# VectorE's list in a turn reordered, and a new order of the steps of the first two images, in a two-layer attention kernel

**Profiler page.** The page is one execution under the profiler, slowest core; times in us unless marked ns, Lnnn a source line. Parts: engine busy times, 40 slices in busy tenths (PEclk is TensorE's granted clock), DMA queues, the critical chain, the costliest instruction groups (busy, mean ns, idle before and its releaser), DMA issues.

```text
span 835.3 us, 9682 instructions
## 1 busy us (share of the span) xinstructions
PE 785.2 (94%) x3756; PEld 639.7 (77%) x3756; DVE 555.3 (66%) x789; ACT 471.0 (56%) x609; POOL 158.1 (19%) x139
## 2 busy tenths in 40 slices
PE   5688899999999989999999999999999999999998
PEld 4567677887787867887788777887678788888786
DVE  5564576878667685676857777586865756375665
ACT  3774763658645575455755566545765457444343
POOL 3600014112110331003310033100421024103300
PEclk9999999999999999999999999999999999999999
DMA  7000001001100011000200011000100001000101
GB/s 226 0 1 1 1 1 50 1 1 52 50 1 1 1 58 44 1 1 1 100 2 1 1 48 53 2 1 1 50 1 1 2 1 50 1 1 1 50 1 51
DMA packets 10365, 18.98 MB, mean 23 GB/s; under 512 B 2128, under 2 KB 3920, under 8 KB 10320
## 3 DMA queue, kind: packets, MB, share of 16 engines
q1 hardware_dynamic: 10320, 18.36, 6.3%
HBM read 9.97 MB, written 8.39 MB: 22 GB/s over the span
## 4 chain that ended last, share of the span: by engine, by line
PE 68%; DVE 20%; ACT 8%; issue 3%; DMA 1%; SPq 0%; ACTq 0%; DVEq 0%
PE ring L515 21%; PE ring L517 20%; PE ring L516 20%; PE ring L525 3%; DVE pt_lo L937 2%; ACT prob L734 2%; DVE neg_raw L922 2%; DVE x_lo L852 2%; DVE bn L980 2%; PE ring L535 2%; DVE h_lo L860 2%; DVE res L973 2%; DVE neg_max L920 2%; ACT ring L755 1%; DVE pt_lo L940 1%
## 5 line engine op out<-in xcount | busy, mean ns | idle before, releaser
L515 PE MATMUL ring<-pt_hi,v_hi 128*128 128x512 f32 x512 | 203.5, 398 | 3.0 <-issue 2.0
L517 PE MATMUL ring<-pt_hi,v_lo 128*128 128x512 f32 x512 | 201.3, 393 | 0.0
L516 PE MATMUL ring<-pt_lo,v_hi 128*128 128x512 f32 x512 | 201.1, 393 | 0.0
L734 ACT ACTIVATE prob<-ring,neg_max 128x1024 f32<-128x1024 f32 x64 | 71.5, 1118 | 178.3 <-DVE neg_max L923 178.3
L922 DVE TENSOR_REDUCE neg_raw<-ring 128x1 f32<-128x1024 f32 x64 | 77.9, 1217 | 88.1 <-PE ring L517 88.1
L457 POOL TENSOR_TENSOR v_lo<-v_f,v_hi 128x512 fp32r<-128x512 f32 x32 | 42.9, 1341 | 431.4 <-ACT v_hi L772 431.4
L515 PEld LDWEIGHTS ring<-pt_hi,v_hi 128*128 128x128 f32 x512 | 96.6, 189 | 26.4 <-issue 5.9
L517 PEld LDWEIGHTS ring<-pt_hi,v_lo 128*128 128x128 f32 x512 | 96.6, 189 | 21.0
L516 PEld LDWEIGHTS ring<-pt_lo,v_hi 128*128 128x128 f32 x512 | 96.7, 189 | 18.3
L515 PE MATMUL ring<-h_hi,query_hi 128*128 128x512 f32 x256 | 100.9, 394 | 4.9 <-DVE spread L958 4.6
L937 DVE TENSOR_TENSOR pt_lo<-prob,pt_hi 128x1024 fp32r<-128x1024 f32 x64 | 83.3, 1302 | 31.6 <-ACT pt_hi L745 31.3
(11 more groups left out here) (117 smaller groups left out, 1222.6 us busy)
## 6 DMA issues: line engine op xcount, KB each, us to landing
out_y<-res SPq DMA_DIRECT2D x32, 256.0 KB, 2.1
x_in<-in_x SPq DMA_DIRECT2D x7, 1024.0 KB, 4.8
x_in<-in_x SPq DMA_DIRECT2D x2, 512.0 KB, 5.2
h_f<-in_wv_t SPq DMA_DIRECT2D x1, 256.0 KB, 5.2
res<-in_wq SPq DMA_DIRECT2D x1, 256.0 KB, 6.5
res<-in_wk SPq DMA_DIRECT2D x1, 256.0 KB, 6.8
res<-in_wv SPq DMA_DIRECT2D x1, 256.0 KB, 7.2
res<-in_wp_t SPq DMA_DIRECT2D x1, 256.0 KB, 7.0
```

What stands on the lines that cost most here:

```text
L515: mm(out, w_hi, m_hi, start=first, stop=False)
L516: mm(out, w_hi, m_lo, start=False, stop=False)
L517: return mm(out, w_lo, m_hi, start=False, stop=last)
L734: activation(prob[:, p % PROBS], ring[:, slot], ACT.Exp, bias=neg_max[:, k % 2:k % 2 + 1], accum_out=row_sum[:, k % 2:k % 2 + 1]).then_inc ...
```

**Timings so far.**

| | before |
|---|---|
| median of 3 runs | 841.65 us (836.8 to 841.92) |
| profiled execution | 837.13 us, span 835.3 us |
| PE (TensorE) busy | 785.2 us, 94% |
| PEld (weight load) busy | 639.7 us, 77% |
| DVE (VectorE) busy | 555.3 us, 66% |
| ACT (ScalarE) busy | 471.0 us, 56% |
| POOL (GpSimd) busy | 158.1 us, 19% |
| chain that ended last, by engine | PE 68%, DVE 20%, ACT 8%, issue 3%, DMA 1% |

**Reference program.**

```python
# x: 8 images x 256 channels x 1024 positions, float32. Two attention layers, image by image.
def layer0(x, Wq, bq, Wk, bk, Wv, bv, gamma):      # Wq, Wk: 32 x 256; Wv: 256 x 256
    q = einsum('oc,bcn->bno', Wq, xf) + bq
    k = einsum('oc,bcn->bon', Wk, xf) + bk[None, :, None]
    v = einsum('oc,bcn->bon', Wv, xf) + bv[None, :, None]
    attn = softmax(einsum('bnc,bcm->bnm', q, k), axis=-1)
    return gamma[0] * einsum('bcj,bij->bci', v, attn) + x

def layer1(x, norm_w, norm_b, q_w, q_b, k_w, k_b, v_w, v_b, proj_w, proj_b):   # 256 x 256
    h_ = group_norm(x, norm_w, norm_b)              # 32 groups, over 8 channels x 1024 positions
    q = einsum('oc,bcn->bon', q_w, h_) + q_b[None, :, None]     # k and v alike
    attn = softmax(einsum('bct,bcs->bts', q, k) / sqrt(256), axis=-1)
    out = einsum('bcs,bst->bct', v, attn)
    return x + einsum('oc,bcn->bon', proj_w, out) + proj_b[None, :, None]
```

**Change tried.** Norm products of images 1 to 6 are both guests of the value tile 3 of the next image (before: of tiles 2 and 3), the second of them after the step's values; the norm product is read ahead of the value tiles of a step. The statistics are taken in two halves in two steps. The low part of x is made in halves, at the end of one step and in the middle of the next. First image: scores are made in a row with the weight products between them, value tiles 2 and 3 and the projections of image 1 come after them; VectorE takes the weight products, GpSimd splits value tiles 0 and 1 out of a copy in v1_f, image 1's x is split into h_hi and h_lo, and GpSimd makes x_hi of image 2. The second image's projections, statistics, norm products and scores come a step earlier. Functions ahead of those shown are as in the kernel above.

```diff
-PLACE = {("qk", 1, 0): 0, ("qk", 1, 1): 3}
+PLACE = {("qk", 1, 0): 2, ("value0", 0, 2): 3, ("bias", 0, 0): 0}
 PLACE.update({("weights", 0, m): 3 for m in range(4)})
+PLACE.update({("keys", 0, k): 0 for k in range(3, TILES)})
+PLACE.update({("scores", 1, k): 1 for k in range(7)})
+PLACE.update({("value0", 1, m): m // 2 for m in range(3)})
 PLACE.update({("value1", IMAGES - 1, m): m for m in (2, 3)})
 PLACE.update({("value1", 0, 0): 2, ("value1", 0, 1): 3, ("value1", 0, 2): 2, ("scores", 2, 5): 3,
               ("value1", 0, 3): 2})
 
 
-HOST = {("norm", 0, 0): ("qk", 2, 1), ("norm", 0, 1): ("value0", 2, 0)}
-HOST.update({("norm", i, m): ("value0", i + 1, 2 + m) for i in range(1, IMAGES - 1) for m in range(2)})
-GUEST = {host: guest for guest, host in HOST.items()}
-
-
-H_LO_HALVES = (0, IMAGES - 1)
+HOST = {("qk", 1, 1): ("qk", 1, 0), ("value0", 0, 3): ("value0", 0, 2),
+        ("norm", 0, 0): ("qk", 2, 1), ("norm", 0, 1): ("value0", 2, 0)}
+HOST.update({("norm", i, m): ("value0", i + 1, 3) for i in range(1, IMAGES - 1) for m in range(2)})
+GUESTS = {}
+for _guest, _host in HOST.items():
+    GUESTS.setdefault(_host, []).append(_guest)
+
+
+H_LO_HALVES = (IMAGES - 1,)
 
 
...
@@ -71,41 +77,33 @@
 
 def first_image():
 
-    steps = [Step(slots=(0, 1, 2, 3)) for _ in range(2)]
-    steps += [Step(slots=(0, 1, 2)), Step()]
-    steps[0].sides = tiles("qk", 0, (0, 1)) + tiles("value0", 0, (0, 1))
-    steps[1].late = tiles("scores", 0, (0, 1, 2)) + tiles("value0", 0, (2,))
-    steps[1].late += tiles("scores", 0, (3,)) + tiles("value0", 0, (3,)) + tiles("scores", 0, (4,))
-    for m, k in enumerate((5, 6, 7)):
-        steps[2].late += tiles("weights", 0, (m,)) + tiles("scores", 0, (k,))
-    steps[2].log = steps[2].shifts = 0
-    steps[2].late += tiles("weights", 0, (3,))
-    steps[2].take_weights = True
-    steps[3].sides = tiles("qk", 1, (0,))
-    steps[3].late = tiles("shift", 0, (0,))
-    for k in range(TILES + 2):
-        step = Step(("keys", 0, k) if k < TILES else None, (0, 0, k - 2) if k >= 2 else None, 1)
-        if k == 0:
-            step.sides = tiles("qk", 1, (1,))
-        if k == 2:
-            step.late = tiles("scores", 1, (0,))
-        if 3 <= k <= 5:
-            step.early = tiles("scores", 1, (k - 2,))
-        if 6 <= k <= 8:
-            step.early = tiles("scores", 1, (k - 1,))
-        if k in (4, 6):
-            step.sides = tiles("value0", 1, (k // 2 - 2,))
-        steps.append(step)
-    steps[4 + 5].sides = tiles("bias", 0, (0,))
-    steps[4 + 5].late = tiles("scores", 1, (4,))
-    steps[4 + 8].early_log = 1
-    steps[4 + 8].sides = tiles("value0", 1, (2,))
-    steps[4 + 8].late = tiles("shift", 1, (0,))
-    steps[4 + 9].sides = tiles("keys", 1, (0,))
-    steps[4 + 9].late = tiles("value0", 1, (3,))
-    steps.append(Step(("keys", 1, 1)))
-    steps[-1].split_x = 2
-    return steps
+    start, scores, opening = Step(slots=(0, 1, 2, 3)), Step(slots=(0, 1, 2)), Step()
+    start.sides = tiles("qk", 0, (0, 1)) + tiles("value0", 0, (0, 1))
+    scores.late = tiles("scores", 0, (0, 1, 2))
+    for m in range(4):
+        scores.late += tiles("weights", 0, (m,)) + tiles("scores", 0, (3 + m,))
+    scores.late += tiles("scores", 0, (7,))
+    scores.take_weights = True
+    opening.opening = True
+    opening.sides = tiles("qk", 1, (0, 1)) + tiles("value0", 0, (2,))
+    opening.late = tiles("shift", 0, (0,))
+    steps = [Step(("keys", 0, k), (0, 0, k - 2) if k >= 2 else None) for k in range(TILES)]
+    steps[0].sides = tiles("value0", 0, (3,))
+    steps[0].rest = True
+    steps[1].late = tiles("scores", 1, (0,))
+    for k in range(1, 6):
+        steps[k + 2].early = tiles("scores", 1, (k,))
+    steps[4].sides = tiles("value0", 1, (0,))
+    steps[5].sides = tiles("bias", 0, (0,))
+    steps[6].sides = tiles("value0", 1, (1,))
+    steps[5].x_lo_end, steps[6].x_lo_end = (2, 0), (2, 1)
+    s8, s9, s10 = Step(None, (0, 0, 6)), Step(None, (0, 0, 7)), Step(("keys", 1, 1))
+    s8.early = tiles("scores", 1, (6, 7))
+    s8.early_log = 1
+    s8.late = tiles("value0", 1, (2,))
+    s9.sides = tiles("shift", 1, (0,))
+    s9.late = tiles("keys", 1, (0,))
+    return [start, scores, opening] + steps + [s8, s9, s10]
 
 
...
@@ -113,33 +111,35 @@
     steps = [Step(("keys", 1, k), (0, 1, k - 2), 1) for k in range(2, TILES)]
     steps += [Step(None, (0, 1, 6)), Step(None, (0, 1, 7)), Step()]
     s2, s3, s4, s5, s6, s7, e8, e9, e10 = steps
-    s3.split_x_lo = 2
-    s4.statistics = 0
-    s4.sides = tiles("qk", 2, (0,))
-    s5.sides = tiles("qk", 2, (1,)) + tiles("norm", 0, (0,))
-    s6.early = tiles("scores", 2, (0,))
-    s6.sides = tiles("value0", 2, (0,)) + tiles("norm", 0, (1,))
-    s7.hidden = s7.hidden_lo = 0
-    s7.early = tiles("scores", 2, (1,))
-    s7.sides = tiles("value0", 2, (1,))
+    s2.banks_first = 0
+    s2.sides = tiles("value0", 1, (3,))
+    s2.statistics = (0, 0), (0, 1)
+    s3.sides = tiles("qk", 2, (0,))
+    s4.sides = tiles("qk", 2, (1,)) + tiles("norm", 0, (0,))
+    s5.early = tiles("scores", 2, (0,))
+    s5.sides = tiles("value0", 2, (0,)) + tiles("norm", 0, (1,))
+    s6.early = tiles("scores", 2, (1,))
+    s6.sides = tiles("value0", 2, (1,))
+    s6.hidden = s7.hidden_lo = 0
+    s7.early = tiles("scores", 2, (2,))
     e8.banks_first = 4
     e8.sides = tiles("query", 0, (0,))
-    e8.late = tiles("scores", 2, (2,))
+    e8.late = tiles("scores", 2, (3,))
     e9.banks_first = 4
     e9.sides = tiles("query", 0, (1,))
-    e9.late = tiles("scores", 2, (3,))
     e10.sides = tiles("value1", 0, (0,)) + tiles("scores", 2, (4,)) + tiles("value1", 0, (1,))
     ones = [Step(("logits", 0, k), (1, 0, k - 2) if k >= 2 else None) for k in range(TILES)]
     ones[0].late = tiles("value1", 0, (2,)) + tiles("scores", 2, (5,))
     ones[1].late = tiles("value1", 0, (3,))
-    ones[2].statistics = 1
+    ones[2].statistics, ones[3].statistics = ((1, 0),), ((1, 1),)
     ones[3].late = tiles("scores", 2, (6,))
-    ones[4].sides = tiles("value0", 2, (2,)) + tiles("norm", 1, (0,))
+    ones[4].sides = tiles("value0", 2, (2,))
     ones[4].late = tiles("scores", 2, (7,))
     ones[4].log = ones[5].shifts = 2
-    ones[5].sides = tiles("value0", 2, (3,)) + tiles("norm", 1, (1,))
+    ones[5].sides = tiles("value0", 2, (3,)) + tiles("norm", 1, (0,))
+    ones[5].late = tiles("norm", 1, (1,))
     ones[6].sides = tiles("shift", 2, (0,))
-    ones[5].split_x = ones[6].split_x_lo = 3
+    ones[5].split_x, ones[5].x_lo_end, ones[6].x_lo_mid = 3, (3, 0), (3, 1)
     return steps + ones
 
...
@@ -184,11 +184,11 @@
         for m, s in ((2, 8), (3, 9)):
             steps[s].late = tiles("value1", i - 1, (m,))
     if has(i):
-        steps[11].statistics = i
-        for m, s in enumerate((12, 13)):
-            steps[s].sides += tiles("norm", i, (m,))
+        steps[11].statistics, steps[12].statistics = ((i, 0),), ((i, 1),)
+        steps[13].sides += tiles("norm", i, (0,))
+        steps[13].late += tiles("norm", i, (1,))
     if has(i + 2):
-        steps[13].split_x, steps[14].split_x_lo = i + 2, i + 2
+        steps[13].split_x, steps[13].x_lo_end, steps[14].x_lo_mid = i + 2, (i + 2, 0), (i + 2, 1)
     return steps
 
...
@@ -214,7 +214,7 @@
                 BEFORE[_layer, _image, _slot] = _last.get(_slot)
                 _last[_slot] = ("phase", PHASE_NO[_layer, _image], _slot)
         if _k == TILES - 1:
-            if _layer == 0 and STEPS[_n + 1].tile:
+            if _layer == 0 and _image >= 2:
                 STEPS[_n + 1].evacuate = (_layer, _image)
             else:
...
@@ -467,6 +473,15 @@
                 G.tensor_copy(ident_r[:], ident_s[:]).then_inc(S["small_ready"], 1)
                 link(G.tensor_scalar(gbv[:], bv0_s[:], gamma_s[:], None, ALU.mult))
 
+            def first_values0():
+
+                for m in range(2):
+                    two = slice(2 * m, 2 * m + 2)
+                    pool.wait_ge(S["value0_taken"], m + 1)
+                    link(G.tensor_copy(v0_hi[:, two], v1_f[:, m]))
+                    G.tensor_tensor(v0_lo[:, two], v1_f[:, m], v0_hi[:, two].bitcast(F32),
+                                    ALU.subtract).then_inc(S["value0_first"], 1)
+
             def bias_rows():
                 pool.wait_ge(S["weights_loaded"], 16 * 11)
                 for rows, b in ((bv_rows, bv_s), (bq_rows, bq_s)):
...
@@ -485,12 +500,18 @@
             G.memset(unit[:], 1.0).then_inc(S["ones_ready"], 1)
             pool.wait_ge(S["ones_ready"], 3)
             small_things()
+            first_values0()
+            first_split_x()
+            bias_rows()
             pool.wait_ge(S["x0_loaded"], 16)
             pool.wait_ge(x_loaded[0], x_loads(0))
             residual0(0)
-            first_split_x()
-            bias_rows()
             split_weights()
+            pool.wait_ge(x_loaded[0], x_loads(2))
+            pool.wait_ge(S["ring_ready"], RING_NO["value0", 0, 3] + 1)
+            for half in range(HALVES):
```

(211 more changed lines are left out.)

2 lines of the change are left out of this document (1 added, 1 removed).

**Estimate beforehand.** TensorE was taken to bound the kernel, busy 785.2 of 835.3 us. Steady turns 5 - 1, opening 3 + 3.4 - 1, in all 9.4 us off 841.65, gave 832 us, range 824 to 840.

**Outcome.** Run time went down by 3.6%.

| | before | after |
|---|---|---|
| median | 841.29 us (836.8 to 841.92, 4 runs) | 809.36 us (808.19 to 811.66, 4 runs) |
| profiled execution, span | 837.13, 835.3 us | 809.52, 807.7 us |
| PE busy, and not busy | 785.2, 50.1 us | 778.9, 28.8 us |

The ratio of the times is 0.9635, 95% interval 0.9595 to 0.9675. The two traces are 27.6 us apart. The medians are 31.9 apart; the other 4 us belong to executions of the kernel before that were longer than its profiled one, and no trace here shows them. They go with the clock granted to TensorE: the profiled execution had a mean of 0.994 of full speed, while twelve later executions of the kernel before, of 839.3 to 841.7 us, had 0.983 to 0.989. The kernel after had 0.992 to 0.994.

What follows compares the result with a forecast made beforehand.

Steps and rivals of the forecast that it cites:

- TensorE bounds the kernel, and only idle time can be won: Whole kernel: TensorE is busy 785.2 of 835.3 us and its products stay, so the change can win idle time only.
- The waits for q at the start of a turn: Steady turns: the wait for q stems from the turn's start, where the list is unchanged; left in, no gain counted.
- Moving halves of x_lo and splitting the statistics: Steady turns: takes nothing off VectorE and may delay a tile elsewhere; 1 us given back.
- The norm product's wait: Steady turns: logits tiles no longer wait for VectorE's norm product read; about 0.9 us in some six turns, 5 us won.
- The opening: Until 210 us: 3 us of row-sum waits and 3.4 of x_lo's second wait and mean_var won, 1 back for new waits.
- The strongest way to the other side: VectorE's longer list delays probabilities, 1 us in each of six turns, 12 in the opening; about 860 us, no separate chance.
- The prediction's sum for the steady turns: Steady turns: 5 us from the norm product's wait less 1 us for moving x_lo halves and splitting the statistics.

**Why the prediction was wrong: a wait that begins in the turn before.**

The prediction said 832 us, range 824 to 840; the kernel took 809.4.

- **TensorE bounds the kernel, and only idle time can be won: right in the main.** Its time outside busy fell from 50.1 to 28.8 us of the span, 21.3 of the 27.6 us between the profiled executions. The other 6.3 us are listed as busy time, and most of them seem to go with the waits, as the product behind a wait is listed with 0.47 us instead of 0.39: per 100 us in the steady turns the time outside busy was 3.5 us before and 0.5 after, and a turn became 3.8 us shorter. The remaining 4 of the 31.9 us between the medians go with a granted clock that was lower in most executions of the kernel before (0.983 to 0.989 of full speed, after 0.992 to 0.994); the prediction had no term for it.
- **The waits for q at the start of a turn were left in, because "the list is unchanged" there: this is the step that failed. The waits arose at the end of the turn before, in the block of x_lo that the change moved. This move is the main cause of the measured outcome: it alone is worth 9.7 us of the 31.9, and in the steady turns 2.6 us of the 3.8 that each lost.** VectorE made both halves of x_lo there in 3.45 us, so the maximum of the last logits tile began 2.7 us after TensorE had ended it (387.13 against 384.47), and the delay passed unchanged through exponential, probabilities and copies to q. TensorE then waited for prob (0.6), q (1.3) and q again (0.7) in each turn. With x_lo alone put back as it was, a turn took 98.5 us instead of 95.9 and the kernel 819.1 instead of 809.4.
- **Moving halves of x_lo and splitting the statistics "takes nothing off VectorE and may delay a tile elsewhere", 1 us back: wrong sign for both.** The work of x_lo indeed stays, but its place counts. Made whole ahead of the value tile, where VectorE had stood idle for 1.69 us, it costs nothing either: 810.1 us, turns of 95.9. So the split in halves is not what brought the gain. Up to 1.1 of the 2.7 us of delay may be due to GpSimd, which worked beside the pair at the old place (see the last section).
- **The norm product's wait goes, 5 us: right for the wait, but it takes two of the moves.** With norm products and statistics both put back the wait was there again (4.7 us in five turns), a turn was 1.2 us longer and the kernel took 814.7. With the statistics alone in one piece again, the same logits tile waited 0.5 us for a value tile's low part, and a turn was 0.8 us longer. The prediction saw no use in splitting the statistics.
- **The opening, 6.4 us won and 1 given back, 5.4 in all: right in kind, too small.** With all steady parts put back the new order of the first two images was worth 10.2 us by the spans of the profiled executions, and 12.9 by medians, which hold the clock's part. The named waits went: x_lo's second (1.7), mean_var (1.7), and 5.5 of the 6.8 us for row sums, of which the prediction counted 3. With image 0's statistics two steps and what depends on them one step later again, mean_var's wait was back (1.7) and the kernel took 814.0, about 1 us of it by the clock. How the rest divides between the first image's list and the early x_lo of image 2 was not measured.
- **The strongest way to the other side**, a longer list that delays probabilities, did occur, but small: new waits for prob of 2.5 and 1.3 us and a longer one for the shift pair (2.3 instead of 1.3), all in the first two images.

The prediction's sum for the steady turns was 4 us over the whole kernel; what came was 15.5 us in four turns and 1.3 in the one before them; the rest of the gain is the opening and the clock. VectorE was busy for 70% of the time and its work did not shrink, but one of its instructions was late once in each turn, and that set the time.

**What to carry to other kernels.**

Trace a wait of the bounding engine back to the first instruction that started with no idle time ahead of it although its input had long been ready; the block right before that one is what to move, even if it lies in the turn before, as here 5 to 10 us ahead of the waits, and on an engine that is 70% busy. Look on that engine for idle time before an unrelated wait, and put the block there. Where two readers hold up the same tile, move both: with only the norm product's reader moved, the wait of 0.9 us in each turn became one of 0.5 for the other reader.

**What the runs showed of the hardware.**

The second half of x_lo was slower at the old place. In the kernel before, the instructions that make x_lo took 1205 to 2317 ns, in the kernel after 1200 to 1226.

GpSimd's timelines beside the turn's end, kernel before, then after:

```profile
383.39 1.55 POOL L457 TENSOR_TENSOR v_lo<-v_f,v_hi 128x512 fp32r<-128x512 f32 x1 [43.97 <-ACT v_hi L772]
384.90 1.67 POOL L417 TENSOR_TENSOR rstd<-var_eps,neg_half 128x2 f32<-128x2 f32 x1
```

```profile
367.12 1.61 POOL L463 TENSOR_TENSOR v_lo<-v_f,v_hi 128x512 fp32r<-128x512 f32 x1 [42.81 <-ACT v_hi L801]
368.69 0.69 POOL L423 TENSOR_TENSOR rstd<-var_eps,neg_half 128x2 f32<-128x2 f32 x1
```

In the kernel before, the pair of x_lo began at 382.57, its second instruction some 1.2 us later, inside GpSimd's v_lo, which ended at 384.94; it took 1.1 us longer than the first, about what was left of v_lo, and GpSimd's rstd took 1.67 us instead of 0.69. In the turn with image 3's x_lo, still in the kernel before, no GpSimd instruction ran beside the pair, and it took 2.34 us:

```profile
184.25 2.34 DVE L852 TENSOR_TENSOR x_lo<-x_in,x_hi 128x1024 fp32r<-128x1024 f32 x2
```

The Trainium skill, page "SBUF — State Buffer", section "Who interferes with whom", says that a VectorE instruction with two SBUF inputs contends with a GpSimd instruction that reads SBUF, and that the ports they share are held by one of them at a time. The trace agrees: the second instruction of the pair took 2.3 instead of 1.2 us and ended 1.1 us after v_lo, about the length of an undisturbed one.

So 1.1 of the 2.7 us by which the maximum was late may have come from this overlap. That share is read from the traces only: no run kept the old place in a steady turn and took the overlap away. In the turn with image 3's x_lo, where it was absent, the maximum began 0.4 us late, but no value tile came between there either.
